# Attention with exponentials one step behind the row maxima, and both row-sum inversions in that step

**Profile.** One profiled execution on the slowest core, in us unless ns is written; L12 is line 12 of the kernel. 1 busy time (PEld: TensorE's weight loads), 2 busy tenths in 40 slices (PEclk: granted clock), 3 DMA queues, 4 the chain that ended last, 5 costly groups with the idle time before them and its releaser, 6 DMA issues. The chain is left out here.

```text
span 1661.6 us, 43453 instructions
## 1 busy us (share of the span) xinstructions
PE 1497.3 (90%) x11448; PEld 1216.6 (73%) x11448; DVE 942.9 (57%) x4033; ACT 1019.0 (61%) x3463; POOL 1030.4 (62%) x1662
## 2 busy tenths in 40 slices
PE   6999999999999999999999999999379999999970
PEld 4777777777777777777777777777258888888860
DVE  4666667566666766766575676657323333333327
ACT  6766666666666666666666666666036666666646
POOL 7856565665656566564756656475456666667644
PEclk9999999999999999999999999999679999999985
DMA  7100000000000000000000000000012232111126
GB/s 219 33 11 11 10 11 10 20 10 10 10 10 11 10 20 10 10 11 10 10 19 11 10 10 11 10 8 11 4 37 49 51 95 102 48 46 49 47 86 243
DMA packets 67620, 58.38 MB, mean 35 GB/s; under 512 B 30736, under 2 KB 56464, under 8 KB 67472
## 3 DMA queue, kind: packets, MB, share of 16 engines
q1 hardware_dynamic: 53136, 33.79, 7.3%
q0 software_dynamic: 13184, 18.85, 4.1%
q10 hardware_dynamic: 1152, 4.19, 0.6%
HBM read 38.49 MB, written 18.30 MB: 34 GB/s over the span
## 5 line engine op out<-in xcount | busy, mean ns | idle before, releaser
L386 POOL TENSOR_TENSOR p_sb<-p_sb,rinv 128x256 f32<-128x256 f32 (+1 forms) x1024 | 493.8, 507 | 396.7 <-DVE rinv L546 395.9
L496 ACT ACTIVATE p_sb<-psS,nmax 128x256 f32<-128x256 f32 (+1 forms) x1024 | 423.7, 424 | 304.9 <-DVE nmax L589 304.9
L589 DVE CUSTOM_DVE_ANT_0 psS<-psS,mask 128x256 f32<-128x256 f32 (+1 forms) x1024 | 336.2, 391 | 133.3 <-PE psS L734 128.1
L553 DVE COPY pT_sb<-psPT 128x384 f32<-128x384 f32 x512 | 283.8, 554 | 8.9 <-PE psPT L745 4.5
L734 PE MATMUL psS<-qk_sb 64*128 64x256 f32 (+1 forms) x2048 | 239.4, 352 | 13.6 <-ACT qk_sb L447 13.6
L734 PEld LDWEIGHTS psS<-qk_sb 64*128 64x128 f32 x2048 | 182.0, 188 | 87.5 <-issue 37.1
L745 PE MATMUL psPT<-ident,p_sb 128*128 128x128 f32 x1536 | 230.3, 285 | 8.1 <-POOL p_sb L386 7.7
L766 PE MATMUL psYZ<-pT_sb,v_sb 128*64 128x256 f32 (+1 forms) x2048 | 223.9, 340 | 0.5 <-ACT yT_sb L468 0.5
L496 ACT ACTIVATION_READ_ACCUMULATOR p_sb<-psS,nmax 128x1 f32 x1024 | 212.7, 208 | 0.0
L745 PEld LDWEIGHTS psPT<-ident,p_sb 128*128 128x128 f32 x1536 | 164.7, 141 | 43.8 <-issue 6.8
L990 POOL DMA_INDIRECT y<-y_sb,slots x136 | 133.8, 984 | 90.0 <-ACT y_sb L1032 87.6
(11 more groups left out here) (141 smaller groups left out, 2690.7 us busy)
## 6 DMA issues: line engine op xcount, KB each, us to landing
xT_raw<-in_xT SPq DMA_DIRECT2D x32, 128.0 KB, 2.1
x_res<-in_x SPq DMA_DIRECT2D x32, 128.0 KB, 2.2
w_raw<-in_w SPq DMA_DIRECT2D x16, 256.0 KB, 6.2
x<-x_cur SPq DMA_DIRECT2D x32, 128.0 KB, 1.9
x_all<-x SPq DMA_DIRECT2D x4, 1024.0 KB, 9.5
ya<-y SPq DMA_DIRECT2D x8, 512.0 KB, 4.5
yb<-y SPq DMA_DIRECT2D x8, 512.0 KB, 5.5
out<-o ACTq DMA_DIRECT2D x8, 512.0 KB, 3.2
```

The source lines that it names most:

```text
L386: last = nc.gpsimd.tensor_tensor(p[:, h, o:o + w], p[:, h, o:o + w], rinv[j][:, h, c:c + 1].to_broadcast([P, w]), ALU.mult)
L496: nc.scalar.activation(p_sb[at.par(0, PB)][:, h * PH + o:h * PH + o + w], S[j][:, h * BANK + o:h * BANK + o + w], ACT.Exp, bias=nmax[j][:, ...
L553: nc.vector.tensor_copy(pT_sb[at.par(off)][:, h * PH:h * PH + PH], PT[:, h * BANK:h * BANK + PH]).then_inc(pT_evac, 1)
L589: nc.vector.tensor_tensor_reduce(out=s_ap, in0=s_ap, in1=mask[:, 2 * P - w:], scale=1.0, scalar=3.0e38, op0=ALU.add, op1=ALU.min, accum_ou ...
```

**Timings so far.**

| | before |
|---|---|
| median of 3 runs | 1665.58 us (1664.8 to 1668.34) |
| profiled execution | 1663.4 us, span 1661.6 us |
| TensorE matmul busy | 1497.3 us (90%) |
| TensorE weight load busy | 1216.6 us (73%) |
| VectorE busy | 942.9 us (57%) |
| ScalarE busy | 1019.0 us (61%) |
| GpSimd busy | 1030.4 us (62%) |
| granted TensorE clock | 0.966 |

**Computes.**

```python
q = einsum('qdh,bcd->bhcq', Q, x) * sq          # k, v alike
att = einsum('bhcq,bhCq->bhcC', q, k) / d_query
att = where(causal, att, -inf)
p = softmax(att, axis=-1)
y = einsum('bhcC,bhCv->bhcv', p, v)
z = einsum('dvh,bhcv->bcd', W, y) * (sqrt(d_embed / d_value) / num_heads)
x = layernorm(x + z)
...
probs = softmax(x_flat @ Wg)                    # top 2 of 8 experts, weights renormalised
hidden = silu(x W1) * (x W3)
x = layernorm(x + sum over the top 2 of weight * (hidden W2))
```

**Change tried.** In step n ScalarE now makes the exponentials of pair n-1 (not n), whose maxima were taken in the step before. Its order in a step is: first head's exponentials, the copy of y, the copies of other work in T, second head's exponentials, then the copy of q|k. VectorE inverts both sums of pair n-1 behind the maxima of pair n, with the copies of pT between. All that follows moves by a step: scaling, transposes (n-3), copies of pT, values (n-4), the copy of y (n-5), the mix (step 4), the moments, x1's transposes (step 0) and the logits (step 1), the value projections (steps 2, 3, 5, 6) and the routing. The two last VectorE parts of the routing share a step, and the eight scatters of a trip are spread 3, 3, 2 over three steps instead of 2 each over four. Buffers and the operations themselves stay.

```diff
--- before.py
+++ after.py
@@ -44,9 +44,10 @@
     GROUPS = 2 * (C // P) * 2
     H, HD = wz.shape[:2]
     NP = H // 2
-    CHOOSE, GATES, ASSIGN, SCATTER = NP, NP + 2, NP + 3, NP + 4
+    CHOOSE, ASSIGN, SCATTER = NP + 1, NP + 4, NP + 5
     VC = 4
-    V_AT = {1: 0, 2: 1, 4: 2, 5: 3}
+    V_AT = {2: 0, 3: 1, 5: 2, 6: 3}
+    SCATTERS = [(0, 3), (3, 6), (6, 8)]
     PB = 4
     TC = C // P
     TRIPS = NB // 2
@@ -377,9 +378,9 @@
 
         def scale(at):
 
-            n = at.pair(0)
-            j = at.par(0)
-            p = p_sb[at.par(0, PB)][:].rearrange("p (h k) -> p h k", h=2)
+            n = at.pair(-1)
+            j = at.par(-1)
+            p = p_sb[at.par(-1, PB)][:].rearrange("p (h k) -> p h k", h=2)
             for h in range(2):
                 wait_alone(pool, consts, (rinv_done, n * 2 + (h + 1)))
                 for c, (o, w) in enumerate(PIECES):
@@ -395,7 +396,7 @@
             nc.gpsimd.tensor_tensor(xT_lo[j][:], xT_raw[j][:], xT_hi[j][:].bitcast(F32), ALU.subtract).then_inc(xt_split, 1)
 
         def step(at):
-            if at.hp == 5 and at.has_batch(-1):
+            if at.hp == 6 and at.has_batch(-1):
                 j = at.bpar(-1)
                 b = at.batch(-1)
 
@@ -405,19 +406,19 @@
                 pool.wait_ge(cen_done, b + 1)
                 nc.gpsimd.tensor_tensor(x1_cur[j][:], x1_cen[j][:], rstd[j][:].unsqueeze(2).to_broadcast([P, TC, D]),
                                         ALU.mult).then_inc(x1_ready, 1)
-            if at.has(0):
+            if at.has(-1):
                 scale(at)
             if at.first:
                 split_piece(at.k)
-            if at.has_route(CHOOSE):
+            if at.has_route(CHOOSE + 1):
                 advance(at.trip())
             if at.k % (2 * NP) >= SCATTER and at.has_route(at.k % (2 * NP)):
-                for g in range(2):
-                    scatter(at.trip(), (at.k % (2 * NP) - SCATTER) * 2 + g)
+                for g in range(*SCATTERS[at.k % (2 * NP) - SCATTER]):
+                    scatter(at.trip(), g)
             if at.hp == NP - 1 and at.has_batch(2):
                 split(at.batch(2), at.bpar(2), (at.i + (at.kb + 2) // 2) * 16 + 16)
 
-            if at.hp == 4 and at.has_batch(-1):
+            if at.hp == 5 and at.has_batch(-1):
                 j = at.bpar(-1)
                 b = at.batch(-1)
                 wait(pool, stats_done, b + 1)
@@ -463,13 +464,17 @@
 
             n = at.pair(off)
             act.wait_ge(y_done, n + 1)
-            if at.hp == 4:
+            if at.hp == 5:
                 wait(act, z_step, at.batch(0))
             nc.scalar.activation(y_sb[:, at.hp_of(off)], Y, ACT.Copy).then_inc(y_evac, 1)
 
         def aux_copy(at):
 
             if at.hp == 0 and at.has_batch(-2):
+                act.wait_ge(x1T_done, at.batch(-1))
+                wait(act, logits_done, at.batch(-2))
+                nc.scalar.activation(x1T_sb[:], T[:, 0:C], ACT.Copy).then_inc(x1T_evac, 1)
+            if at.hp == 1 and at.has_batch(-2):
                 b, jt = at.batch(-2), at.bpar(-2) * TC
                 act.wait_ge(logits_done, b + 1)
                 wait(act, onehot_ready, at.batch_trip(-2))
@@ -480,34 +485,30 @@
                 act.wait_ge(prefix_done, at.trip() + 1)
                 wait(act, place_ready, at.trip())
                 nc.scalar.activation(counts_sb[:], T[:, 0:(GROUPS + 1) * E], ACT.Copy).then_inc(prefix_evac, 1)
-            if at.hp == NP - 1 and at.has_batch(-1):
-                act.wait_ge(x1T_done, at.batch(0))
-                wait(act, logits_done, at.batch(-1))
-                nc.scalar.activation(x1T_sb[:], T[:, 0:C], ACT.Copy).then_inc(x1T_evac, 1)
 
         def exps(at, h):
-            n = at.pair(0)
-            j = at.par(0)
+            n = at.pair(-1)
+            j = at.par(-1)
             if h == 0:
                 wait(act, pT_done, (n - (PB - 1)) * 2)
                 wait(act, rinv_done, (n - 1) * 2)
             act.wait_ge(max_done, n * 4 + (h * 2 + 2))
             for c, (o, w) in enumerate(PIECES):
-                nc.scalar.activation(p_sb[at.par(0, PB)][:, h * PH + o:h * PH + o + w], S[j][:, h * BANK + o:h * BANK + o + w], ACT.Exp,
+                nc.scalar.activation(p_sb[at.par(-1, PB)][:, h * PH + o:h * PH + o + w], S[j][:, h * BANK + o:h * BANK + o + w], ACT.Exp,
                                      bias=nmax[j][:, h, c:c + 1], scale=-1.0,
                                      accum_out=rsum[j][:, h, c:c + 1]).then_inc(p_ready, 1)
 
         def step(at):
-            if at.has(-4):
-                y_copy(at, -4)
+            if at.has(-1):
+                exps(at, 0)
+            if at.has(-5):
+                y_copy(at, -5)
             aux_copy(at)
-            if at.has(0):
-                exps(at, 0)
+            if at.has(-1):
+                exps(at, 1)
             if at.has(1):
                 qk_copy(at, 1)
-            if at.has(0):
-                exps(at, 1)
-            if at.has_route(GATES):
+            if at.has_route(CHOOSE + 2):
                 act.wait_ge(gap_ready, at.trip() + 1)
                 wait(act, entry_ready, at.trip())
                 nc.scalar.activation(egap[:], gap[:], ACT.Exp).then_inc(egap_ready, 1)
@@ -556,8 +557,8 @@
 
             b, j = at.batch(-1), at.bpar(-1)
             dve.wait_ge(z_step, b + 1)
-            if at.has(-4):
-                dve.wait_ge(y_evac, at.pair(-3))
+            if at.has(-5):
+                dve.wait_ge(y_evac, at.pair(-4))
             dve.wait_ge(xr_landed[j], (at.i + (at.kb - 1) // 2) * 16 + 16)
             wait(dve, x1_ready, b - 1)
             nc.vector.tensor_tensor(r_sb[j][:], Z.rearrange("p (t d) -> p t d", t=TC), x_res[j][:], ALU.add).then_inc(r_ready, 1)
@@ -574,9 +575,7 @@
             last.then_inc(stats_done, 1)
 
         def step(at):
-            if at.has(-1):
-                invert(at, -1, 1)
-            if at.hp == 4 and at.has_batch(-1):
+            if at.hp == 5 and at.has_batch(-1):
                 residual(at)
             if at.has(0):
 
@@ -588,21 +587,22 @@
                         s_ap = S[j][:, h * BANK + o:h * BANK + o + w]
                         nc.vector.tensor_tensor_reduce(out=s_ap, in0=s_ap, in1=mask[:, 2 * P - w:], scale=1.0, scalar=3.0e38,
                                                        op0=ALU.add, op1=ALU.min, accum_out=nmax[j][:, h, c:c + 1]).then_inc(max_done, 1)
-            if at.has(-2):
-                copy_pT(at, -2, 0)
-            if at.has(0):
-                invert(at, 0, 0)
-            if at.has(-2):
-                copy_pT(at, -2, 1)
-            if at.hp == 4 and at.has_batch(-1):
+            if at.has(-3):
+                copy_pT(at, -3, 0)
+            if at.has(-1):
+                invert(at, -1, 0)
+            if at.has(-3):
+                copy_pT(at, -3, 1)
+            if at.has(-1):
+                invert(at, -1, 1)
+            if at.hp == 5 and at.has_batch(-1):
                 moments(at)
             if at.has_route(CHOOSE):
                 choose_first(at.trip())
             if at.has_route(CHOOSE + 1):
                 choose_second(at.trip())
-            if at.has_route(GATES):
+            if at.has_route(ASSIGN):
                 gates(at.trip())
-            if at.has_route(ASSIGN):
                 assign(at.trip())
 
         T4 = GROUPS // 2
@@ -787,7 +787,14 @@
         def aux(at):
 
             if at.hp == 0 and at.has_batch(-2):
-                pe.wait_ge(x1T_evac, at.batch(-2) + 1)
+                pe.wait_ge(x1_ready, at.batch(-1))
+                wait(pe, lg_ready, at.batch(-2))
+                j = at.bpar(-2)
+                for t in range(TC):
+                    last = nc.tensor.transpose(T[:, t * P:t * P + P], x1_cur[j][:, t], ident[:])
+                last.then_inc(x1T_done, 1)
+            if at.hp == 1 and at.has_batch(-2):
+                pe.wait_ge(x1T_evac, at.batch(-1))
                 for t in range(TC):
                     last = nc.tensor.matmul(T[:, t * E:t * E + E], x1T_sb[:, t * P:t * P + P], wg_sb[:], start=True, stop=True)
                 last.then_inc(logits_done, 1)
@@ -806,24 +813,17 @@
                     last = nc.tensor.matmul(after, ones_b[:], either_b[:, t:t + 1].to_broadcast([P, GROUPS - 2 * t - 1, E]),
                                             start=False, stop=(t == GROUPS // 2 - 1), skip_group_check=True)
                 last.then_inc(prefix_done, 1)
-            if at.hp == NP - 1 and at.has_batch(-1):
-                pe.wait_ge(x1_ready, at.batch(0))
-                wait(pe, lg_ready, at.batch(-1))
-                j = at.bpar(-1)
-                for t in range(TC):
-                    last = nc.tensor.transpose(T[:, t * P:t * P + P], x1_cur[j][:, t], ident[:])
-                last.then_inc(x1T_done, 1)
 
         def aux_gone(at):
 
             if at.hp == 0 and at.has_batch(-2):
-                pe.wait_ge(lg_ready, at.batch(-2) + 1)
+                pe.wait_ge(x1T_evac, at.batch(-1))
```

(14 more changed lines are left out.)

**Predicted.** The prediction took TensorE as nearly full in attention, waiting at a step's start for ScalarE's q|k copy. Its terms, 32 + 6 - 6 - 3, gave 29 us gained; it expected 1637 us, range 1615 to 1661.

**Outcome.** Faster: a run takes 0.7% less time than it did.

| | before | changed |
|---|---|---|
| median (8 runs each) | 1665.19 us (1658.25 to 1672.86) | 1653.44 us (1650.06 to 1658.66) |
| ratio to before | | 0.993, 95% interval 0.9907 to 0.9954 |
| span of the profiled execution | 1661.6 us | 1648.3 us |
| TensorE matmul busy | 1497.3 us (90%) | 1501.8 us (91%) |

The change gained 11.7 us (0.7%), where the forecast's sum came to 29 us.

The account below looks back on a forecast made before the run.

Parts of the forecast that it names:

- The early q|k copy: At a step's start in attention: ScalarE copies q|k 0.21 us sooner, less some 0.03; gains 1.0 us per batch, 32 us.
- The scatters: Three scatters a step instead of two keep GpSimd's scaling back, where TensorE already waits 7.7 us; costs 6 us more.
- VectorE's pause at the loop's edge: Pause stays, 12 times for 43.9 us; q|k no longer hangs on it, transposes do; gains 0.5 us each, 6 us.
- One more step at the end: The pipeline, one step deeper, needs one more step at the end; costs 3 us.
- The way to the slower side: VectorE hands pT over late, transposes wait some 0.1 us more in 256 steps, plus GpSimd's backlog: 1675 us; slower 0.12.

**Why the forecast was wrong in size.**

**The main cause.** The change carried a part that was priced at 6 us and cost some 39 us: the eight indirect scatters of a loop trip (16 steps, each one pair of heads) were moved from 2, 2, 2, 2 over the last four steps to 3, 3, 2 over the last three. With the scatters back at 2, 2, 2, 2, from the step of the mix (the output projection) on, and all else as changed, the kernel took 1614.84 us in place of 1653.44. What the deeper pipeline gained was mostly handed back at the end of every trip. The run changes two things at once, the number in a step and the step where they begin, and these were not separated; with 4, 2, 2, which puts four of them at the mix, the kernel took 1608.72 us, so a burst does no harm by itself where GpSimd has nothing else to do.

**The early q|k copy: right.** The forecast said that a step loses 0.29 or 0.13 us to ScalarE's exponentials in front of the q|k copy, and that nearly all of it comes back. The twelve ordinary steps of a trip went from 53.58 to 52.18 us, 1.40 us less; the forecast's terms for these steps come to about 1.5 us (2.0 us per trip less 0.13 us for each of the other four). Steps with other work first gained 0.11 to 0.19 us, those that begin with scores 0.17 us.

**The scatters: the step that failed.** The forecast took the 7.7 us for which TensorE's transposes waited for GpSimd and added 6 us. But that wait says little of what GpSimd can still take (and half of it lies behind the last scores: up to 1160 us it is 3.7 us). In the kernel before, with two scatters a step, GpSimd already needed 4.4 us from one scaling to the next there (796.43 to 800.85), and it hardly showed, since VectorE's pause at the loop's edge stretched one step to 6.6 us on average. Three scatters of 1.0 us with 0.3 us between them, and 1.9 us of scaling, take 5.7 us from one scaling to the next, and 8.1 us in the step that also has the work on x1, where TensorE's steps take 3.3 to 4.1 us: GpSimd falls behind by some 4 us and then by 2 us more, just after 5.75 us of idleness in the mix. In the changed kernel the transposes waited 1.30 us for the first head and started again behind the second, x1's transposes waited 0.69 us, and the granted clock fell from 1.00 to 0.82 and 0.70 in the two stretches of 3.6 us from there on; the projection matmuls took 0.41 us in place of 0.28. The Trainium skill ("TensorE: Matmul & The Clock Gate", Part 1) describes the lower level as what an idle array falls back to; the trace agrees: the clock is 0.82 in the stretch with the idle time, and 1.00 in the same step without it. The four steps around the edge took 19.47 us; with the scatters spread, 16.75 us. That is 2.72 us per trip, 38 us over the 14 trip ends at which it occurs, and 38.6 us were measured. Waits and clock share the loss about evenly: TensorE's waits for GpSimd (for the scaling and for x1) come to 39.0 us in the changed kernel and to 19.1 us with the scatters spread, and the mean granted clock from 100 to 1100 us is 0.98 and 1.00, which is some 20 us (an estimate: 0.02 of 1000 us).

**VectorE's pause at the loop's edge: a second step that failed.** The forecast gave 0.5 us per trip for q|k no longer hanging on that pause, and expected the transposes to hang on it still. They do not. With the scatters out of the way the four steps around the edge went from 18.83 to 16.75 us, 2.08 us less, of which the early copy gives 0.5 us if these steps gain 0.13 us each; so it is some 1.6 us per trip, 20 us over the 13 pauses, where 6 us were forecast. (With 4, 2, 2 the kernel before stayed at 18.92 us, so that moving the scatters alone does not do it.) From trip to trip the edge of the kernel before takes between 17.6 us (pause 2.85 us) and 20.7 us (pause 4.44 us); with the change and 2, 2, 2, 2 it takes 16.7 to 16.8 us in all 13, with pauses from 1.94 to 2.97 us. The deeper pipeline swallows the pause. This gain was hidden under the backlog.

**One more step at the end: 5 us, not 3.** From the last scores of the attention stage to the first transpose of the expert stage it took 54.45 us before (1160.71 to 1215.16) and 59.62 us after (1143.83 to 1203.45). This stretch also depends on the scatters: with 4, 2, 2 on both sides it took 48.58 and 54.77 us, so that the extra step costs some 6 us like for like.

**The way to the slower side did not come.** It was that VectorE, with both inversions behind the maxima, hands pT over too late in each of 256 steps. The ordinary steps show no such wait: VectorE stands idle before its maxima (1.69 and 0.80 us in two steps in a row). GpSimd's backlog, which that sentence named as an extra, was the real cost.

**What was luck.** By these terms, as an estimate, the early copy gave 30 us (32 forecast) and the swallowed pause 20 us (6), and the scatters cost 39 us (6) and the longer end 5 us (3): a gain of 6 us, where 11.7 us were measured. The two large misses go opposite ways and partly cancel; with the 6 us that were forecast for the pause, these terms would give no gain at all.

**What to carry to other kernels.**

When a change moves an engine's side work by a step, add up what that engine must do in each single step and set it against the step's time, not against the waits of the trace before: a small wait can mean that another wait, which the change removes, hides the engine's backlog. Then look for the step in which the engine stands idle, and put the burst there; here the same eight scatters cost 39 to 45 us less when they began in the mix. And price a change with the disputed part held equal on both sides: with the scatters 4, 2, 2 on both sides the pipeline change was worth 52.8 us (1661.49 to 1608.72), and looked like 11.7.

**What the runs showed of the hardware.**

- An indirect scatter of 128 rows holds GpSimd for 0.99 us, with 0.30 us before the next one starts, while its data lands 3.8 us after issue (medians of 128 in the kernel before). The Trainium skill ("Perfetto Trace Analysis", DMA Instruction — SWDGE (GPSIMD)) says that such an instruction ends, in the profile, with its last descriptor and not with the data; the trace agrees, since the next scatter starts 1.3 us after the one before, when that one's data has not landed. What counts for the other work on GpSimd is the 1.3 us.
- In all six kernels VectorE stands still for 1.9 to 4.8 us at the 13 trip edges where the loop jumps back, and not at the edges into and out of the loop; no releaser in the profile explains it. Each of these 78 pauses ends 0.9 to 1.7 us after a DMA packet of the kind "instruction" has landed (queue q14, 8 KB). That fits a VectorE that waits for its instructions to be fetched after the jump; no run tested it, and the profile does not tell for which engine a packet is.
